# A routed expert layer: weights carried in the row blocks, a three-term down projection, and weight splits moved among the attention heads

## The diff under test

A row carries its gated routing weight in a 258th column, so the weight is worked out before the scatter. ScalarE applies it when it takes a block's result out of PSUM. The four quarters of the results are loaded separately, two issued by SyncE and two by ScalarE; VectorE adds a quarter's two slots, then adds that to x, 512 columns an instruction. The down weights are split too, which makes 19 chunks of weights in place of 11, and the hidden rows get a high and a low part. All 19 splits are placed 0.45 head apart, from 9.2 heads before the end.

```diff
-ROW = DM + 1
+ROW = DM + 2
...
-WCHUNKS = 11
-EARLY_LOW = 8
+WCHUNKS = 19
...
-    "m_weight": 17.3, "m_scatter": 16.8,
+    "m_weight": 15.9, "m_scatter": 16.8,
...
-    "z_weight": 21.0, "z_scatter": 14.0,
+    "z_weight": 12.0, "z_scatter": 14.0,
...
     for j in range(WCHUNKS):
-        yield END - 4.1 + 0.25 * j, "w_split", j
-        yield (END - 4.0 + 0.25 * j if j < EARLY_LOW else LAST + 0.2 * (4.5 + 0.1 * j)), "w_low", j
+        yield END - 9.2 + 0.45 * j, "w_split", j
+        yield END - 9.05 + 0.45 * j, "w_low", j
...
+        def results_home(queue, batches):
...
+            for b in batches:
+                queue.dma_start(both[:, 2 * b:2 * b + 2], d["by_slot"][0:2 * T, :].rearrange("(p i s) c -> p i s c", i=NT, s=2)[:, 2 * b:2 * b + 2]
+                                ).then_inc(s[f"ld_both{b}"], 16)
+            for b in batches:
+                queue.wait_ge(s["out_done"], b + 1)
+                queue.dma_start(d["out"][b].rearrange("(h p) c -> p h c", p=P), x[:, 2 * b:2 * b + 2, :]).then_inc(s["ld_out"], 16)
...
+            results_home(sp, [0, 2])
...
-                for c in range(2):
-                    last = pe.matmul(ps[:, 6 + k % 2, 0:DM], bh[k % 2][:, c * P:c * P + P], DN[c][:, bass.ds(e, 1), :],
-                                     start=(c == 0), stop=(c == 1))
-                last.then_inc(s["down_done"], 1)
+                three(pe, ps[:, 6 + k % 2, 0:DM],
+                      [(bhH[k % 2][:, c * P:c * P + P], bhL[k % 2][:, c * P:c * P + P], DNH[c][:, bass.ds(e, 1), :], DNL[c][:, bass.ds(e, 1), :])
+                       for c in range(2)]).then_inc(s["down_done"], 1)
...
+            def b_hH(k):
+                act.wait_ge(s["hidT_done"], AHEAD + k + 1)
...
+                act.copy(bhH[k % 2], ps[0:F2, 4 + k % 2, 0:DM]).then_inc(s["hid_hi"], 1)
...
-                act.copy(yb[k % NYB], ps[:, 6 + k % 2, 0:DM]).then_inc(s["down_evac"], 1)
+                act.wait_ge(s[f"ld_xb{XB_GROUP[k]}"], 16 * XB_GROUPS[XB_GROUP[k]])
+                act.activation(yb[k % NYB], ps[:, 6 + k % 2, 0:DM], ACT.Copy, scale=xrows[k][:, DM + 1:DM + 2]).then_inc(s["down_evac"], 1)
...
             s_hid(6)
             s_hid(7)
+            results_home(act, [1, 3])
...
-                dve.tensor_copy(bh[k % 2], ps[0:F2, 4 + k % 2, 0:DM]).then_inc(s["hid_lo"], 1)
+                dve.tensor_tensor(bhL[k % 2], ps[0:F2, 4 + k % 2, 0:DM], bhH[k % 2].bitcast(F32), ALU.subtract).then_inc(s["hid_lo"], 1)
...
-                dve.wait_ge(s[f"ld_both{b // 2}"], 16)
-                for i in range(2 * b, 2 * b + 2):
-                    for slot in range(2):
-                        link(dve.scalar_tensor_tensor(x[:, i, :], both[:, i, slot, :], tcw[:, i, slot:slot + 1], x[:, i, :],
-                                                      ALU.mult, ALU.add))
-                    dve.sem_inc(s["out_done"], 1)
+                z = slice(2 * b, 2 * b + 2)
+                dve.wait_ge(s[f"ld_both{b}"], 16)
+                link(dve.tensor_tensor(both[:, z, 0, :], both[:, z, 0, :], both[:, z, 1, :], ALU.add))
+                dve.tensor_tensor(x[:, z, :], x[:, z, :], both[:, z, 0, :], ALU.add).then_inc(s["out_done"], 1)
...
+            routed_sum(0)
             s_out(5)
             s_out(6)
-            routed_sum(0)
             routed_sum(1)
+            routed_sum(2)
             s_out(7)
-            routed_sum(2)
             routed_sum(3)
...
             def w_low(j):
-                c_ = weight_chunk[j]
+                high, raw, low = weight_chunk(j)
                 pool.wait_ge(s["wsplit"], j + 1)
-                pool.tensor_tensor(elow[:, c_], eraw[:, c_], rA[:, c_].bitcast(F32), ALU.subtract).then_inc(s["wsplitL"], 1)
+                pool.tensor_tensor(low, raw, high.bitcast(F32), ALU.subtract).then_inc(s["wsplitL"], 1)
```

More of the change, by code:

```diff
@@ L300, in build @@
         place = sb("place", [P, NT, 2], U32)
-        tcw = sb("tcw", [P, NT, 2])
         kconst = sb("kconst", [1, 3, 24])
@@ L315, in build @@
         eraw, _, sraw = shared_space(("eraw", [P, 8192], F32), ("gap", [P, 15360], F32), ("sraw", [P, 5152], F32))
-        elow, _, stager, _ = shared_space(("elow", [P, 8192], F32R), ("gap2", [P, 9216], F32), ("stager", [P, 6144], F32R), ("gap3", [P, 5152], F32))
+        elow, _, stager, slow = shared_space(("elow", [P, 8192], F32R), ("gap2", [P, 9216], F32), ("stager", [P, 6144], F32R), ("slow", [P, 5152], F32R))
         cwb = cstage[:, 0:TAPS * DI].rearrange("p (j e) -> p j e", j=TAPS)
@@ L375, in build, with weight_chunk @@
         GUH, GUL = [a.rearrange("p (k e f) -> p k e f", k=2, e=E) for a in (rA[:, 0:5632], elow[:, 0:5632])]
-        DN = [a.rearrange("p (e c) -> p e c", e=E) for a in (eraw[0:F2, 5632:7680], sraw[0:F2, 0:2048])]
+        DNH = [a.rearrange("p (e c) -> p e c", e=E) for a in (rA[0:F2, 5632:7680], stager[0:F2, 2048:4096])]
+        DNL = [a.rearrange("p (e c) -> p e c", e=E) for a in (elow[0:F2, 5632:7680], slow[0:F2, 0:2048])]
         shG = [sraw[:, 2048 + 704 * k:2752 + 704 * k] for k in range(2)]
         shD = sraw[:, 3456:4224].rearrange("p (c o) -> p c o", c=3)
-        weight_chunk = [slice(512 * j, 512 * j + 512) for j in range(WCHUNKS)]
+        def weight_chunk(j):
+            c_ = slice(512 * j, 512 * j + 512)
+            if j < 11:
+                return rA[:, c_], eraw[:, c_], elow[:, c_]
+            if j < 15:
+                return rA[0:F2, c_], eraw[0:F2, c_], elow[0:F2, c_]
+            at = 512 * (j - 15)
+            return stager[0:F2, 2048 + at:2560 + at], sraw[0:F2, at:at + 512], slow[0:F2, at:at + 512]
         sg = [work[:, 512 * i:512 * i + FS] for i in range(2)]
@@ L386, in build @@
         bxH, bxL = [[stager[:, 512 * i + c:512 * i + c + 256] for i in range(2)] for c in (0, 256)]
-        bh = [stage[0:F2, 1024 + 512 * i:1024 + 512 * i + 256] for i in range(2)]
+        bhH, bhL = [[stager[0:F2, 1024 + 512 * i + c:1024 + 512 * i + c + 256] for i in range(2)] for c in (0, 256)]
         both = eraw[:, 0:4096].rearrange("p (i s c) -> p i s c", i=NT, s=2)
@@ L397, in build @@
         rank = inT[:, 200:216].rearrange("p (i e) -> p i e", i=2)
-        ke = work[0:1, 8964:8964 + 24 * E].rearrange("p (k e) -> p k e", k=24)
+        ke = work[0:1, 8972:8972 + 24 * E].rearrange("p (k e) -> p k e", k=24)
         xmf = cstage[:, :].rearrange("p (k t) -> p k t", k=2)
@@ L411, in build @@
                      "sc_done hmax exps hrec pnorm_done PT_done PT_evac U_done U_evac y_done x3_done "
-                     "mln mpow mxn mxT_done mxT_evac rl_done rneg rexp masked rank_done place_done xms_copy scattered blocks_ready "
-                     "wsplit wsplitL s_gate s_up silu_done mul_done hidT_done hid_lo down_done down_evac "
+                     "mln mpow mxn mxT_done mxT_evac rl_done rneg rexp masked weight_done rank_done place_done xms_copy scattered blocks_ready "
+                     "wsplit wsplitL s_gate s_up silu_done mul_done hidT_done hid_hi hid_lo down_done down_evac "
                      "b_xT b_xH b_xL b_gu out_done "
                      + " ".join(f"ld_xb{j}" for j in range(len(XB_GROUPS))) + " " + " ".join(f"stored{j}" for j in range(NYB)) + " "
-                     + "ld_both0 ld_both1"
+                     + "ld_both0 ld_both1 ld_both2 ld_both3"
                      ).split():
@@ L419, in build @@
         block = ctx.enter_context(nc.Block())
+        def results_home(queue, batches):
+            for j in range(NYB):
+                queue.wait_ge(s[f"stored{j}"], 16 * len(range(j, BLOCKS, NYB)))
+            queue.wait_ge(s["b_gu"], BLOCKS)
+            for b in batches:
[4 more added lines that the diff above has]
+                queue.dma_start(d["out"][b].rearrange("(h p) c -> p h c", p=P), x[:, 2 * b:2 * b + 2, :]).then_inc(s["ld_out"], 16)
         @block.sync
@@ L1109, in w_split @@
             def w_split(j):
-                c_ = weight_chunk[j]
+                high, raw, _ = weight_chunk(j)
                 act.wait_ge(s["piece_done"], 16 * B)
                 act.wait_ge(s["ld_routed"], 32)
-                act.copy(rA[:, c_], eraw[:, c_]).then_inc(s["wsplit"], 1)
+                if j >= 15:
+                    act.wait_ge(s["ld_shared"], 32)
+                    act.wait_ge(s["sc_done"], 14 * GRP)
+                act.copy(high, raw).then_inc(s["wsplit"], 1)
             def z_table(_):
@@ L1150, in b_silu @@
                 act.activation(sg[k % 2][:, 0:F], ps[:, k % 2, 0:F], ACT.Silu).then_inc(s["silu_done"], 1)
+            def b_hH(k):
+                act.wait_ge(s["hidT_done"], AHEAD + k + 1)
+                if k >= 2:
+                    act.wait_ge(s["down_done"], AHEAD + k - 1)
+                act.copy(bhH[k % 2], ps[0:F2, 4 + k % 2, 0:DM]).then_inc(s["hid_hi"], 1)
             def b_y(k):
@@ L1193, in _ @@
                     b_silu(k + 1)
+                if 0 <= k < BLOCKS:
+                    b_hH(k)
                 if 0 <= k - 1:
@@ L1585, in m_weight @@
```

(9 more changed lines are left out.)

## What the kernel has to compute

```python
logits = x @ gate_weight.T                       # x: 1024 rows of 256, E = 8
topk_w, topk_idx = top_k(softmax(logits), 2)
topk_w = topk_w / (sum(topk_w) + 1e-20)
cw = zeros((T, E)).at[arange(T)[:, None], topk_idx].add(topk_w)
g = silu(einsum('th,efh->tef', x, w_gate)) * einsum('th,efh->tef', x, w_up)   # F = 176
expert_out = einsum('tef,ehf->teh', g, w_down)
y = einsum('te,teh->th', cw, expert_out)
y = y + swiglu_mlp(x, sw_gate, sw_up, sw_down)   # shared expert, 352 wide
x = x + tanh(g_ffn[1]) * y                       # x here before its layernorm
```

## Baseline

| | |
|---|---|
| median of 3 runs | 671.13 us (669.17 to 672.82) |
| profiled execution | 672.38 us, span 670.5 us |
| TensorE busy, whole span | 571.7 us (85%) |
| VectorE, ScalarE, GpSimd busy | 486.4, 358.0, 425.1 us |
| 520 to 550 us: TensorE, GpSimd busy | 29.36, 21.49 us of 30 |
| 550 to 575 us: TensorE, GpSimd busy | 22.25, 17.03 us of 25 |
| 600 to 650 us: TensorE busy | 50.00 us of 50 |
| 650 to 671 us: TensorE, VectorE busy | 9.92, 10.59 us of 21 |

### Profiler output for the unedited kernel

How to read it: one execution, slowest core, us unless ns; L and a number is a source line. 1 busy time by engine, 2 the same in 40 slices (tenths; PEclk the granted TensorE clock), 3 DMA queues, 4 the chain that set the end, 5 groups by cost and what they waited for, 6 DMA issues and landing times.

```text
span 670.5 us, 9544 instructions
## 1 busy us (share of the span) xinstructions
PE 571.7 (85%) x2690; PEld 429.6 (64%) x2690; DVE 486.4 (73%) x1078; ACT 358.0 (53%) x799; POOL 425.1 (63%) x416
## 2 busy tenths in 40 slices
PE   5779778866695788999998979989999998889993
PEld 3444434533353577777777868878887886669982
DVE  4688889979897478786898867987667753534435
ACT  2987876676262483447743458534554457224430
POOL 1087879677394876667766957768876857404440
PEclk9988899987798798999999989999999999989997
DMA  8796011000001000000000000042000220035124
GB/s 293 280 355 206 0 63 57 7 0 1 0 0 32 0 1 0 1 1 1 0 1 9 25 1 1 1 168 74 9 1 1 86 57 1 32 99 148 64 78 166
DMA packets 12922, 38.93 MB, mean 58 GB/s; under 512 B 2720, under 2 KB 9248, under 8 KB 11016
## 3 DMA queue, kind: packets, MB, share of 16 engines
q1 hardware_dynamic: 11000, 33.21, 14.7%
q0 software_dynamic: 1872, 5.12, 2.2%
HBM read 32.15 MB, written 15.51 MB: 71 GB/s over the span
## 4 chain that ended last, share of the span: by engine, by line
PE 39%; DVE 16%; issue 6%; POOL 4%; ACT 3%; SPq 1%; DMA 1%; DVEq 0%; POOLq 0%; ACTq 0%
PE ps L489 9%; PE ps L707 6%; PE ps L732 5%; PE ps L743 4%; DVE hs L1489 3%; PE ps L865 3%; PE ps L719 2%; PE ps L779 2%; PE ps L695 2%; DVE rr L1461 2%; DVE x L1660 1%; DVE stage L1481 1%; ACT work L1092 1%; PE ps L821 1%; DVE stage L1483 1%
## 5 line engine op out<-in xcount | busy, mean ns | idle before, releaser
L1092 ACT ACTIVATE work<-ps,hs,rq 128x256 f32<-128x256 f32 x128 | 71.1, 560 | 112.4 <-DVE hs L1494 112.3
L1707 POOL TENSOR_TENSOR work<-work,bcz 128x512 f32<-128x512 f32 x64 | 81.9, 1288 | 21.7 <-DVE work L1320 21.6
L562 PE MATMUL ps<-work,nwin 128*128 128x512 f32 x128 | 72.7, 652 | 13.2 <-DVE stage L1326 7.1
L1752 POOL TENSOR_TENSOR work<-work 128x512 f32<-128x512 f32 x60 | 62.4, 1040 | 28.4 <-ACT work L1085 27.9
L1489 DVE TENSOR_REDUCE hs<-ps 128x2 f32<-128x512 f32 x64 | 44.0, 688 | 43.4 <-PE ps L707 43.3
L1772 POOL TENSOR_TENSOR work<-work,hs 128x512 f32<-128x512 f32 x64 | 66.7, 1042 | 11.8 <-DVE hs L1499 11.8
L743 PE MATMUL ps<-G,work 128*128 128x256 f32 x256 | 67.3, 386 | 4.1 <-DVE work L1505 4.0
L1085 ACT COPY work<-ps 128x512 f32<-128x512 f32 x64 | 37.7, 589 | 57.1 <-PE ps L489 57.0
L732 PE MATMUL ps<-work,ctxn 128*128 128x256 f32 x256 | 67.6, 387 | 0.0
L707 PE MATMUL ps<-stage 128*128 128x256 f32 x256 | 66.5, 383 | 0.4 <-DVE work L1320 0.4
L489 PE MATMUL ps<-rA,xT 128*128 128x512 f32 x192 | 57.5, 437 | 7.1 <-DVE x L1419 3.2
(11 more groups left out here) (271 smaller groups left out, 1391.8 us busy)
## 6 DMA issues: line engine op xcount, KB each, us to landing
slots<-in_fill SPq DMA_DIRECT2D x8, 1028.0 KB, 18.9
eraw<-in_gu SPq DMA_DIRECT2D x1, 2816.0 KB
stage<-in_w SPq DMA_DIRECT2D x2, 1024.0 KB, 10.0
G<-in_Wo SPq DMA_DIRECT2D x1, 2048.0 KB, 13.0
eraw<-by_slot SPq DMA_DIRECT2D x2, 1024.0 KB, 6.0
G<-slots SPq DMA_DIRECT2D x13, 128.5 KB, 2.6
work<-slots SPq DMA_DIRECT2D x10, 128.5 KB, 2.1
sraw<-in_sh SPq DMA_DIRECT2D x1, 1088.0 KB
```

Of the source, the lines that this page charges most:

```text
L562: pe.matmul(ps[:, Y_BANK, :], nwin[:, P - CH - CH * jj:2 * P - CH - CH * jj], hC[n % HC], start=(jj == 0), stop=(jj == JT - 1)).then_inc(s ...
L1092: act.activation(Pb[n % 4][:, qt, :], ps[:, n % 2, qt * S:qt * S + S], ACT.Exp, bias=hs[:, n % 4, 2 + qt:3 + qt], scale=rq[:, (n // GRP) % ...
L1707: pool.tensor_tensor(hC[n % HC], hb[n % HB], Cs[hf], ALU.mult).then_inc(s["hc_done"], 1)
L1752: pool.tensor_tensor(psq[p % 2], praw[p % 4], praw[p % 4], ALU.mult).then_inc(s["psq_done"], 1)
```

## A guess before measuring

Bounds in turn: TensorE's beat in the last heads, TensorE without a gap in the block loop, VectorE's adds beside ScalarE's shared-expert tiles at the end. Terms -3.1 + 0.3 + 2.8 + 0.2 - 0.5 = -0.3 us: 670.8 us, range 665.5 to 675.

## Measured

Run time stayed within half a per cent, up by 0.49%.

The changed kernel took 674.0 us (median of 10 runs, 671.36 to 677.01) where the kernel before, run beside it, took 670.15 us (10 runs, 668.45 to 672.82): a ratio of 1.0049, 95% interval 1.0027 to 1.0072, so some 3.3 us slower. The profiled execution took 676.57 us, its span 674.8 us.

What follows compares the result with a forecast made beforehand.

Steps and rivals of the forecast that it cites:

- the delay of the last heads: Last attention heads: low parts on GpSimd make the last residual, and so the final routing, about 2.8 us late.
- GpSimd's queue: Last heads: 3.8 us of GpSimd work in a 3.03 us beat ends the last normalisation about 4.6 us late.
- The slack: Last heads: a normalisation ended at 549.40 but wanted only at 551.98; such slack leaves about 2.8 us late.
- the loop: Loop over 23 row blocks: exact down 0.87 to 0.73 us, 3.1 us saved; hidden-row parts before the last down, +0.3.
- the end: After the loop: 4 us less adding work, but ScalarE's late loads shrink the gain to about 0.5 us.
- the routing: Between heads and blocks: weighting the rows before the scatter adds about 0.2 us.
- The other side: Last heads: GpSimd's and ScalarE's backlog delays routing 7 us, not 2.8, giving 675; slower by over 0.5%, chance 0.26.

## Afterwards

### Why the prediction was wrong

The changed kernel was forecast 0.3 us faster than the kernel before and came out 3.3 us slower. The main cause of the slowdown is the placing of the low parts of the weight splits on GpSimd among the last attention heads. With all 19 of them replaced by fills that read nothing, and everything else of the change kept, the ratio to the kernel before went from 1.0049 to 0.9953, a difference of 0.96% or 6.4 us. With the spreading alone, put on the kernel before with its own 11 chunks, that kernel became slower, 1.0063 (1.0034 to 1.0092). With the fills in place the rest of the change is a gain of about 3 us (in the two traces +1.22 - 2.89 - 1.35 = -3.02 us behind the last heads), and the low parts took back more than that: the last heads came 5.66 us later.

**The step that failed: the delay of the last heads, sized 2.8 us, measured 5.66.** The prediction counted GpSimd's queue forward (1.23 us a low part, 1.04 a normalisation, a beat of 3.03 us on TensorE), took off the slack at the transpositions, and got 2.8 us. The queue was counted right: with VectorE's collision taken away by an edit of one instruction, the last normalisation ended 4.55 us later than in the kernel before, both counted from the normalisation eight heads from the end, where 4.6 was forecast; the last heads were 3.09 us late, and the chain of waits ran along GpSimd's queue. The slack was not: the row given for it (ended at 549.40, wanted at 551.98) has 2.58 us, which would have left 2.0 and not 2.8, and the last normalisation of the kernel before had 1.04 (ended at 557.47, used at 558.51). That 2.8 came close to 3.09 is in part luck. What the step left out is that the low parts also hold up VectorE. Once a head VectorE multiplies 128 x 2 maxima by 128 x 2 scales, both in SBUF, and the softmax waits for it. In the kernel before this took 0.16 us in each of the last four instances. In the changed kernel it took 3.14 us in one head and 3.50 in another, and each time it ended within 0.03 us of the end of a GpSimd instruction; its five instances between 540 and 570 us took 9.54 us together, against 0.83 before. Written as two instructions with one SBUF operand each, these took 0.20 to 0.22 us apiece while low parts ran, the heads came 2.57 us earlier, and the kernel stood at 0.9999 (0.9969 to 1.0030), against 1.0049 (1.0027 to 1.0072). The two intervals overlap slightly; it is the traces that settle it. In them the waits are gone, and from the same normalisation to the end the kernel before took 137.74 us, the changed kernel 140.38, and the changed kernel with that edit 137.96. In the kernel before the same edit gave 1.0013 (0.9987 to 1.0038), so the gain is not the edit's own.

The Trainium skill bears on this in "SBUF — State Buffer", section "Who interferes with whom": a VectorE instruction with two SBUF inputs contends with a GpSimd instruction that reads SBUF, not with one that only writes. The traces agree: the two-operand product waited for subtractions and normalisations, took 0.16 us during a fill, and a reciprocal with one input took 0.17 us inside a run of low parts. The same page of the Trainium skill says under "Summary: rules for kernel authors" that the second to issue is blocked until the first finishes; here two waits of the changed kernel went on through several GpSimd instructions, so the measured price is up to 3.5 us, not the at most 1.25 us of one low part.

A sign of it stood in the profile before. Among the earlier heads, where GpSimd is busier (74.36 of 100 us between 300 and 400, against 1.04 of 3.03 in the last heads), the same instruction was seen at up to 1.41 us, and the chain of waits listed it with 1.02 us at 536.16. A row whose duration is many times its median, for two numbers a partition, raises the question what it waits for.

**Right: the loop.** Six rounded 256-column matmuls were taken at 0.73 us in place of 0.87; they took 0.71. A loop shorter by 2.8 us was forecast, 2.89 was measured from the third block's gate/up on, which is ahead of the first block's down.

**Right in mechanism, small in size: the end.** It was said that ScalarE's two loads leave only behind its last copies for the shared expert, and that this eats most of the gain of 4 us on the adds. They left at 664.18, 7.4 us after SyncE's, and VectorE stood 3.48 us waiting for the first of them. The gain was 1.35 us, not 0.5.

**Sized too small: the routing.** From the last head's copy to the third block 0.2 us was allowed for the weights; it was 1.22. Of that, 0.62 us lies ahead of the first scatter. In the rest TensorE's granted clock has a part: behind the routing's matmuls of 8 columns, where the kernel before kept its clock behind the same ones, it fell, to a mean of 0.61 from 586 to 590 us, so mostly to its lower level of 1.2 GHz (eight matmuls of the shared expert in 4.15 us where the kernel before had 2.61); and behind 2.5 us of which TensorE was busy 0.77 it fell again for the first blocks, to 0.55, as it did in the kernel before, to 0.53. First the changed kernel, then the kernel before:

```profile
586.00:590.00 4.00, 4.00 (x9) 0.61 0.03 9
...
602.50:606.30 3.80, 3.80 (x15) 0.55 0.44 117
```

```profile
594.00:597.50 3.50, 3.50 (x15) 0.53 0.39 111
```

The 1.2 us belong to the rest of the change and not to the low parts: the changed kernel with the product in two instructions and with the fills took 35.24 and 35.30 us in this stretch, and the kernel before with only its own splits spread took 33.58. The eight matmuls took 4.30 and 5.04 us in the former two and 2.61 in the latter. With the fills the first blocks kept the full clock, and the stretch was no shorter. No run isolated the clock, so the split of that 1.22 us stays open.

**The other side.** The strongest way to a slower kernel was named, a backlog in the last heads; its cause was given as GpSimd's and ScalarE's queues. GpSimd's queue is the 3.09 us above. ScalarE's 19 copies cost nothing by themselves: with all of them in place and the low parts replaced by fills, the heads took 30.72 us, against 31.30 before.

Summed up with the measured terms: +5.66 + 1.22 - 2.89 - 1.35 = +2.64 us in the two profiled executions, and 3.3 us by the ratio of the runs (1.8 to 4.8).

### What to carry to other kernels

Before moving elementwise work to GpSimd into a stretch, list VectorE's instructions there that have two SBUF operands, and ask which lie on the way to the next stage; the tiny ones are the ones that a busy share hides. A queue filled beyond the beat (3.8 us of work in 3.03) costs its overflow minus the slack behind it, and that came out near (2.8 us forecast, 3.09 measured without the collision); the neighbour's waits come on top. Where such work must go in, giving the neighbour's instruction one SBUF operand and a scalar from a column took its waits away.

### What the hardware showed that was not expected

- A VectorE instruction of two elements a partition that waited for GpSimd was let in at the first boundary between two GpSimd instructions in some cases (0.70 and 1.05 us between the two low parts of a pair, 1.15 us between a low part and a normalisation) and only at the third in others (3.14, 3.29 and 3.50 us; in the last, a boundary about 0.02 us behind its start is not counted). What decides it was not found.
- The start of the last heads varied by 5.0 us between single profiled executions (529.40 with the fills, 534.42 in the changed kernel, which are the same program up to there), more than the whole effect of the change. A comparison of two traces has to be cut at an instruction just ahead of the change, not at the start.
